# A head's low parts of the probabilities, one step sooner on VectorE, in a fused attention and expert kernel

### Which function is being tuned?

```python
xn = _layernorm(x, axis=-1)
# attention
q = rmsnorm(xn @ q_a_w.T, q_a_ln_w) @ q_b_w.T          # latent of 192, then 16 heads x (128 + 64)
kv_a = xn @ kv_a_w.T                                   # latent of 64, and 64 rotated key columns
kv = rmsnorm(kv_a[..., :64], kv_a_ln_w) @ kv_b_w.T     # 16 heads x (128 + 128)
q_rope = q_rope * cos + rotate_half(q_rope) * sin      # k_rope alike
scores = jnp.einsum('bhqd,bhkd->bhqk', q_full, k_full) * SCALING
scores = jnp.where(causal, scores, jnp.finfo(scores.dtype).min)
attn = jax.nn.softmax(scores, axis=-1)
s = jnp.einsum('bhqk,bhkd->bhqd', attn, v).transpose(0, 2, 1, 3).reshape(B, S, NH * D_V) @ o_w.T
# experts, 64 tokens of each sequence to each
h = gelu(jnp.einsum('becd,edf->becf', xe, w1) + b1, approximate=False)
g = silu(jnp.einsum('becf,efd->becd', h, w2) + b2)
return x + s * g
```

### What does the change do?

The two pieces of a head's low part are made by VectorE in the head's steps 5 and 6 instead of 6 and 7. So in the order of VectorE the 768-column piece stands behind the next head's 256-wide score instead of its 384-wide score, and the 512-column piece, with the reciprocal of the sums, behind the 384-wide instead of the 512-wide. ScalarE's, TensorE's and GpSimd's orders are as before.

```diff
--- before.py
+++ after.py
@@ -55,7 +55,7 @@
 
 LAG_E, MIX = 1, 13
 
-LAG_H, LAG_L = (4, 5), (6, 7)
+LAG_H, LAG_L = (4, 5), (5, 6)
 
 MIXED_TURN, PROJECT = 20, 24
 LATENT_STEPS, FLIP_STEPS = (9, 17, 25, 33), (21, 29, 37, 41)
```

### Where does the old version spend its time?

The page is one execution under the profiler, slowest core; times in us unless marked ns, Lnnn a source line. Parts: engine busy times, 40 slices in busy tenths (PEclk is TensorE's granted clock), DMA queues, the critical chain, the costliest instruction groups (busy, mean ns, idle before and its releaser), DMA issues.

```text
span 979.9 us, 26289 instructions
## 1 busy us (share of the span) xinstructions
PE 947.9 (97%) x9099; PEld 850.9 (87%) x9099; DVE 857.3 (87%) x2301; ACT 776.6 (79%) x2209; POOL 558.5 (57%) x760
## 2 busy tenths in 40 slices
PE   5999999999999999999999999999999999999987
PEld 4888888988898989898889888998989898889876
DVE  5979787686889998999998999899989989999996
ACT  3445455553999889998998898999989998999884
POOL 4324343720785488559746965796589459845500
PEclk9999999999999999999999999999999999999999
DMA  9586863500867858876897578667867886877784
GB/s 314 186 259 197 241 212 129 157 22 9 159 115 145 177 104 153 159 149 110 160 162 144 114 147 180 123 130 147 182 111 141 153 160 112 155 120 146 130 168 100
DMA packets 400531, 146.55 MB, mean 150 GB/s; under 512 B 342672, under 2 KB 394768, under 8 KB 400400
## 3 DMA queue, kind: packets, MB, share of 16 engines
q1 hardware_dynamic: 399488, 144.49, 69.3%
q10 hardware_dynamic: 912, 0.39, 0.1%
HBM read 45.48 MB, written 16.78 MB: 64 GB/s over the span
## 4 chain that ended last, share of the span: by engine, by line
PE 86%; DVE 8%; ACT 3%; issue 2%; DMA 1%; DVEq 0%; POOL 0%; SPq 0%; POOLq 0%
PE bank L262 23%; PE bank L288 14%; PE bank L1351 10%; PE bank L926 8%; PE bank L909 8%; PE bank L1331 8%; PE bank L294 5%; PE bank L1312 3%; DVE split L1241 2%; DVE probs L1209 2%; PE bank L1297 2%; ACT probs L1161 1%; PE bank L833 1%; DMA x_in<-in_L_attn_hidden_states 1%; PE bank L850 1%
## 5 line engine op out<-in xcount | busy, mean ns | idle before, releaser
L1161 ACT ACTIVATE probs<-probs,neg_max 128x128 f32<-128x128 f32 (+3 forms) x512 | 292.3, 571 | 24.6 <-DVE neg_max L1209 22.4
L1209 DVE CUSTOM_DVE_ANT_0 probs<-bank,mask 128x128 f32<-128x128 f32 (+3 forms) x512 | 248.6, 486 | 58.4 <-PE bank L262 50.0
L1241 DVE SCALAR_TENSOR_TENSOR split<-probs,split 128x768 f16<-128x768 f32 x252 | 248.8, 987 | 0.0
L251 POOL TENSOR_TENSOR q_turn<-q_tok,cos 128x256 f32<-128x256 f32 x120 | 110.8, 923 | 183.1 <-ACT q_tok L1141 179.6
L1170 ACT ACTIVATE split<-probs 128x768 f16<-128x768 f32 x252 | 187.3, 743 | 0.0
L262 PE MATMUL bank<-keyt_h,qt_h 128*128 128x256 f32 (+2 forms) x384 | 146.5, 381 | 12.0 <-DVE neg_max L1209 9.1
L1351 PE MATMUL bank<-lat,turned 128*128 128x64 f16 x3840 | 133.8, 193 | 0.5 <-issue 0.5
L711 ACT ACTIVATE gelu<-bank,b1t 128x512 f32<-128x512 f32 x64 | 44.3, 692 | 112.1 <-PE bank L909 109.8
L257 POOL TENSOR_TENSOR q_tok<-q_turn 128x256 f32<-128x256 f32 x120 | 126.6, 1055 | 9.4
L262 PE MATMUL bank<-keyt_h,qt_l 128*128 128x256 f32 (+2 forms) x384 | 129.4, 337 | 0.0
L262 PE MATMUL bank<-keyt_l,qt_h 128*128 128x256 f32 (+2 forms) x384 | 129.2, 337 | 0.0
(11 more groups left out here) (145 smaller groups left out, 2478.9 us busy)
## 6 DMA issues: line engine op xcount, KB each, us to landing
w_in<-in_L_ffn_w SPq DMA_DIRECT2D x16, 1024.0 KB, 6.3
xs<-xt_scratch SPq DMA_DIRECT2D x28, 256.0 KB, 3.3
x_in<-in_L_attn_hidden_states SPq DMA_DIRECT2D x8, 512.0 KB, 5.0
z_scratch<-z SPq DMA_DIRECT2D x16, 256.0 KB, 3.4
gate<-z_scratch SPq DMA_DIRECT2D x16, 256.0 KB, 3.2
aside<-in_L_attn_hidden_states SPq DMA_DIRECT2D x16, 256.0 KB, 3.3
out<-gate SPq DMA_DIRECT2D x16, 256.0 KB, 2.6
turned<-split SPq DMA_TRANSPOSE x252, 3.5
```

Source lines behind the costliest of these rows:

```text
L251: engine.tensor_tensor(q_turn[:, 0], tok, keep["cos"][:, t, :].unsqueeze(1).to_broadcast([P, GH, ROPE]), ALU.mult)
L1161: act.activation(span, span, ACT.Exp, scale=-1.0, bias=neg_max[:, t:t + 1], accum_out=sums[:, h % 2, t:t + 1]).then_inc(s_probs, 1)
L1209: dve.tensor_tensor_reduce(out=probs[:, h % 2, home(t)], in0=score_bank[s % 2][:, 0:N], in1=mask[:, SEQ - N:SEQ], scale=-SCALE, scalar=-NE ...
L1241: dve.scalar_tensor_tensor(split[:, h % 2, 1, cols], probs[:, h % 2, cols], P_SCALE, split[:, h % 2, 0, cols], ALU.mult, ALU.subtract).the ...
```

### How fast was the old version?

| | |
|---|---|
| time, median of 3 | 982.47 us (981.29 to 983.12) |
| profiled execution, its own time | 981.66 us |
| its span | 979.9 us |
| granted TensorE clock, mean | 0.999 |
| PE busy | 947.9 us (97%) |
| VectorE (DVE) busy | 857.3 us (87%) |
| ScalarE (ACT) busy | 776.6 us (79%) |
| GpSimd (POOL) busy | 558.5 us (57%) |
| L1241, low parts on VectorE, x252 | 248.8 us busy, mean 987 ns |
| L1170, high parts on ScalarE, x252 | 187.3 us busy, mean 743 ns |

### What did the forecast say?

TensorE was taken to bound the attention. About half of 31.6 us of its waits, 15 us, less 2 us given back, made 982.5 - 13 = 969.5 us, 8 times in 10 between 959 and 982.

### Faster or slower?

The kernel now needs 0.73% more time.

The changed kernel takes 989.63 us (989.11 to 989.71) where the kernel before takes 982.42 us in the same comparison: the ratio is 1.0073, with a 95% interval of 1.0056 to 1.0091. It is slower by 7.2 us, and the forecast was 969.5 us. The profiled execution has a span of 987.8 us at a granted clock of 0.998, so TensorE's clock has no part in it.

The account below looks back on a forecast made before the run.

Parts of the forecast that it names:

- bank is needed only a step and a half later: At the 384-wide score: it starts 0.7 us or so late in every second head, but its bank is wanted only later.
- The term of the gain: TensorE's waits for VectorE's maxima: about half of 31.6 us go, 15 us; those behind flips and gates stay.
- TensorE is the bound, and its waits for VectorE's maxima are the most that can be won: Attention: PE is 86% of the chain; waits of 22.5 + 9.1 = 31.6 us are about the most to gain.
- These waits come behind the second low part, at the 384-wide scores: After the second low part, the 128-wide score came late and TensorE waited 0.17 us before the 384-wide scores.
- VectorE has room in the step of the 256-wide score: VectorE waits 46.4 us, 0.37 us a head, for the 384-wide scores; the first low part, 0.98 us, moves there.
- The second low part runs ahead of the rotations: Second low part precedes GpSimd's rotation: up to 0.35 us saved in 120 heads, 42 us, none on the path by itself.
- The rotations are behind the low parts now: The second low part comes just ahead of GpSimd's rotation instead of in it, saving VectorE up to 0.35 us a head.
- The first low part waits at times for ScalarE, 2 us: On VectorE, the first low part will at times wait for ScalarE's high part, which gives back 2 us.
- The strongest way to the other side: ScalarE holds up the first low part, 995 us: ScalarE, 0.6 us behind, holds VectorE, scores and TensorE 0.1 us in each of 126 heads: 995 us; slower overall 0.17.

### Why was the prediction wrong?

The main cause of the loss: with the change VectorE makes the second low part, 512 columns, ahead of the 512-wide score, at a place where the first low part and, in odd heads, the mixed turn's low part are already in its queue. The 512-wide score comes late, and its bank is the one that TensorE needs for the 256-wide scores of the next head. With the first low part alone sooner the kernel took 974.7 us; the second sooner as well, which is the change, took 989.6 us; the second alone sooner took 1038.2 us. And with the second low part put back behind the 512-wide score in only heads 3, 5, 7 and 9 of 16, the changed kernel took 974.1 us. TensorE's waits at the 256-wide scores were 1.69 us a sequence before, 2.98 after, 0.04 with the first alone, 9.49 with the second alone and 1.33 with the four put back.

The step that failed: of the scores that the moved low parts would delay, the forecast looked only at the 384-wide one, whose "bank is needed only a step and a half later", and put the delay of the 512-wide one at nothing. That one cost 1.29 us a sequence at the first matmuls of the 256-wide scores. The term of the gain was wrong too: 15 us for the waits behind the second low part, where the 384-wide scores held 0.84 us a sequence, about 7 us in all.

Point by point:

- *TensorE is the bound, and its waits for VectorE's maxima are the most that can be won.* TensorE is the bound, but the 31.6 us added the waits of its weight loads (22.5) and of its matmuls (9.1), which are often one and the same wait. By the spacing of its matmuls 2.53 us a sequence were to be had at the 256-wide and 384-wide scores, about 20 us in eight. The change raised this to 3.10 us with the 128-wide ones.
- *These waits come behind the second low part, at the 384-wide scores.* Right in kind, wrong in share. The forecast read one place of the timeline, a 0.17 us wait, and took it for all. Split by the scores that wait, only 0.84 of 2.53 us a sequence stood there, and these did go. The other 1.69 us stood at the 256-wide scores, which wait for the 512-wide one, and that is the score which the change puts more work in front of. The 15 us in the sum had no row behind them, only "about half".
- *VectorE has room in the step of the 256-wide score.* The room of 46.4 us, 0.37 us a head, was real as a mean, but the first low part takes 0.98 us, and the room was in the even heads alone. In the odd heads, where the mixed turn's low part (0.69 us) stands too, VectorE took up the 384-wide score 0.44 us late before the change, and 1.06 us late after it: 0.6 us more, where the forecast had 0.7.
- *The bank of the 384-wide score is needed only a step and a half later.* True: TensorE asks for it 2.1 us after it ended that score, VectorE's instruction takes 0.55 us, and only 0.12 us a sequence of waits came up there. But a queue in order hands lateness on. In head 7 of sequence 3 the low parts of turned latents, the mixed product, the reciprocal and the second low part followed, and the 512-wide score was taken up 1.7 us late (1.1 before). Its bank is wanted sooner, 1.9 us after the product's end in odd heads and 0.9 in even ones, and VectorE's instruction takes 0.69 us: 1.7 + 0.7 us is over 1.9. In heads 3, 5, 7 and 9 the 512-wide score was 0.97 us late before, as a mean, and 1.66 after. The forecast never asked about the 512-wide score.
- *The second low part runs ahead of the rotations.* Right: 996 to 714 ns a piece, 35 us of VectorE's time. Taking what each low part lasts over its undisturbed 0.66 or 0.95 us, the overlap fell from 46 to 19 us. As forecast, this was worth nothing by itself: with the first part alone sooner it is 48 us and the kernel is 15 us faster than the changed one. The Trainium skill, page "SBUF — State Buffer", section "Who interferes with whom", says that a VectorE instruction with two inputs in SBUF contends with a GpSimd instruction that reads SBUF, and that the port pair which they share is an exclusive lock. The trace agrees: the second low part that began at 312.96, while GpSimd's product (312.89, 0.74 us) ran, took 1.22 us where others take 0.66, and 0.56 us more is close to the 0.67 us that the product still had to run. And of the 126 second low parts in the kernel before, the 92 that began while a GpSimd instruction ran hold all 42 us of their excess, the other 34 none.
- *The rotations are behind the low parts now.* Not everywhere. In sequence 3, head 7, the rotation began at 561.00, when GpSimd had normed the keys, and the first low part, moved to 561.89, began 0.20 us into its second product (561.69, 0.74 us) and took 1.36 us. In the kernel before it took 0.95 us there, and GpSimd's sum, which began 0.10 us after it, took 1.45 us.
- *The first low part waits at times for ScalarE, 2 us.* Too small: 19.4 us in 41 waits, and 15.4 us more for the mixed turn's copy. But it isn't what decided. With the second part alone sooner the first waited for nothing and the kernel was 56 us slower than before. With both parts sooner in the steps of the even heads alone, where these waits had been, they shrank to 0.8 us, so they were for the most part an effect of the odd heads' lateness: when the 512-wide score is late, its exponential is late (ScalarE waited 0.88 us for it at 566.18), and the high part behind it. With the four second parts put back, the wait for the copy stayed at 15.1 us and the kernel was 8.6 us faster than before. A wait of VectorE in the odd heads' queue does cost when it is made longer: with ScalarE's first high part moved ahead of that exponential, the wait for the copy rose to 56.1 us and the kernel to 1015.1 us.
- *The strongest way to the other side: ScalarE holds up the first low part, 995 us.* The outcome lay on that side, for the most part by another way. What VectorE's wait for the mixed turn's copy adds in the changed kernel itself stays open: no run took it away with all else in place.

### What carries over to other kernels?

Work moved up in an engine's queue delays every instruction that it passes, and those behind them. For each of these write down which buffer it frees and who waits for that buffer, before counting the gain at the place that the work has left; here two adjacent pieces of one split had opposite signs, +7.4 us of gain for one and 15 us of loss for the other on top of it. Split an engine's waits by which instruction waits (here by the width of the score), since one line's total of 31.6 us hid two causes of which the change touched one each way. And judge spare time in the heads with the fullest queue, not by its mean.

### What was not expected of the hardware?

An overlap of VectorE with GpSimd in SBUF lengthened low parts by 46 us in the kernel before, and 27 us of it were removed without any gain in time; GpSimd's own busy time fell too, from 558.5 to 508.7 us. One of the two fastest orders has the most of it (48 us). The cost of one queue place is steep and far from additive: the second low part ahead of the 512-wide score cost 15 us where the first part was made a step sooner too, and 56 us where it was not. And a recurring loop through three engines settles to a stable pattern: sequences 1 to 6 take 92.3 us each before (two of them 92.4 and 92.5) and 93.1 us each after (the last 93.2), so that a wait of 0.5 us in a head returns in each sequence.
